# Moving eviction and bias work between the engines and taking the last block apart by tile, in an attention and channel-mix layer

### What does this kernel compute?

```python
# x: (16, 2048, 1024)
def attn(x, w_in, b_in, w_out, b_out):                 # 16 heads of 64
    q, k, v = jnp.split((x @ w_in.T + b_in).reshape(b, l, 16, -1), 3, axis=-1)
    att = jnp.einsum('blhd,bmhd->blmh', q, k) * 0.125
    att = jax.nn.softmax(att, axis=2)
    opt = jnp.einsum('blmh,blhd->blhd', att, v).reshape(b, l, d)
    return opt @ w_out.T + b_out

def ffn(x, W_r, W_k, W_v, mu_r, mu_k):
    x_prev = x shifted by one token, zeros first
    xr = mu_r * x + (1.0 - mu_r) * x_prev
    xk = mu_k * x + (1.0 - mu_k) * x_prev
    return sigmoid(xr @ W_r.T) * (square(relu(xk @ W_k.T)) @ W_v.T)

x = x + attn(layernorm(x))
x = x + ffn(layernorm(x))
```

### What was edited?

- The score rows go from three to four places; the fourth is the `x_ln` buffer, which the second sequence's first norm has left by the second block (`row_place`, `row_free`).
- The bias of V and O is added on TensorE: one more matmul per group with three rows of ones against three bf16 parts of the bias (`bias3`). They replace the `rows` tile, VectorE's add of V's bias and GpSimd's `xb`.
- ScalarE copies the sums of V, of O (but for the last block's last tile) and of the first half of G out of PSUM. GpSimd then adds O to x, and for G's first half multiplies by tanh, and adds the two products. G's second half and the last tile of O stay on VectorE.
- The token shift (`mixk`, `mixr`) stands behind O's groups with `mixr` tile by tile, R waits for its own tile, and R and G stand in runs of four.
- The last block is scored tile by tile. Its `alpha`, V, the products with V, and O of three tiles stand between its scores; what is left follows in `last_stages`. F is made in two parts there (384 and 128 columns), and four weight halves are loaded into score rows that have come free.
- The conversions of the weights to bf16 stand a little differently in the first blocks.

```diff
 
 def pair_no(w, d, lt):
-    return 32 * w + 4 * d + lt
+    return 32 * w + (4 * d + lt if w < 7 else 8 * lt + d)
+
+
+def pair_of(p):
+
+    w, i = p // 32, p % 32
+    return (w, i // 4, i % 4) if w < 7 else (w, i % 8, i // 8)
...
+def last_block(put):
+
+    for half in range(2):
+        for lt in range(4):
+            put(18 + 4 * half + lt, "grp", "V", 7, half, lt)
+    for lt in range(3):
+        put((20, 36, 52)[lt], "alpha", 7, lt)
+        put((36, 38, 53)[lt], "vmul", 7, lt)
     for lt in range(4):
-        put(56 + lt, "xload", w, lt)
-        put(60 + lt, "xb", w, lt)
-    return at
+        put(50 + lt, "xload", 7, lt)
+    for lt in range(3):
+        for half in range(2):
+            put(54 + 2 * lt + half, "grp", "O", 7, half, lt)
+        put(57 + 2 * lt, "ln2", 7, lt)
+        if lt < 2:
+            put(59 + 2 * lt, "norm", "ln2", 7, lt)
+    put(62, "mixk", 7, 0)
...
+def last_stages(add):
+
+    add(("norm", "ln2", 7, 2))
+    add(("alpha", 7, 3))
+    add(("vmul", 7, 3))
+    add(("mixr", 7, 0))
+    add(("mixk", 7, 2))
+    add(("mixk", 7, 1))
+    for half in range(2):
+        add(("grp", "O", 7, half, 3))
+    add(("grp", "R", 7, 0, 0))
+    add(("ln2", 7, 3))
+    add(("norm", "ln2", 7, 3))
+    add(("mixr", 7, 1))
+    add(("mixr", 7, 2))
+    add(("mixk", 7, 3))
+    add(("mixr", 7, 3))
+    add(("grp", "R", 7, 1, 0))
+    for part in range(2):
+        for c in range(8):
+            add(("grp", "F", 7, c, part))
+    for lt in range(1, 4):
+        for half in range(2):
+            add(("grp", "R", 7, half, lt))
+    for half in range(2):
+        for lt in range(4):
+            add(("grp", "G", 7, half, lt))
...
-    turn = {0: 20, 1: 20, 3: 24, 7: 19}.get(w, 15)
+    turn = {0: 20, 1: 20, 3: 24}.get(w, 18)
     for lt in range(4):
-        put(max(turn, 15 + 2 * lt) if w < 7 else 21, "mixk", w, lt)
+        put(max(turn, 15 + 2 * lt), "mixk", w, lt)
+    if w == 6:
+        late = -1
     for lt in range(4):
-        put(max(turn, 22), "mixr", w, lt)
+        put(27 + late + 2 * lt, "mixr", w, lt)
     for c in range(8):
         put(30 + late + c, "grp", "F", w, c, 0)
     for half in range(2):
         for lt in range(4):
-            put(38 + late + 8 * half + 2 * lt, "grp", "R", w, half, lt)
-            put(39 + late + 8 * half + 2 * lt, "grp", "G", w, half, lt)
+            put(38 + late + 8 * half + lt, "grp", "R", w, half, lt)
+            put(42 + late + 8 * half + lt, "grp", "G", w, half, lt)
...
+
+
+def row_place(r):
+
+    if r < 64:
+        return r % 3
+    return (3, 1, 2, 0)[r % 4] if r < 496 else (1, 2, 0)[(r - 496) % 3]
+
...
+def row_of(loc):
+
+    i = (3, row_place(509), row_place(510), row_place(511))[loc - 3]
+    return i, max(r for r in range(512) if row_place(r) == i)
 
...
+        if item == ("score", 251, 0):
+            out.append(("wload", at_row[3]))
+        if item == ("vmul", 7, 3):
+            out.append(("wload", at_row[4]))
+            out.append(("wload", at_row[5]))
+        if item == ("norm", "ln2", 7, 3):
+            out.append(("wload", at_row[6]))
             out.append(("wload", len(loads) - 1))
         if item[0] == "grp":
             g += 1
             for n in by_group.get(g, []):
...
+    for r in range(512):
+        row_free[r] = last_row.get(row_place(r), -1)
+        last_row[row_place(r)] = r
...
                 elif what == "F":
-                    e.wait_ge(s_xk, 8 * (a + 1))
+                    e.wait_ge(s_xk, 60)
+                    e.wait_ge(s_xk7, 2 * (c + 1))
+                elif what == "R" and (a < 7 or c < 2):
+                    e.wait_ge(s_xr, 8 * a + 2 * c + 2)
                 elif what == "R":
-                    e.wait_ge(s_xr, 8 * (a + 1))
+                    e.wait_ge(s_xr7, 2 * (c - 1))
...
-                po = pacc[g % 2][:, :]
+                f0, f1 = f_cols(a, c) if what == "F" else (0, 512)
+                po = pacc[g % 2][:, 0:f1 - f0]
+                if what in ("V", "O"):
+                    if g == gno[("V", 0, 0, 0)]:
+                        e.wait_ge(s_bias, 16)
+                        e.wait_ge(s_ini, 3)
+                    bc = (0 if what == "V" else 1024) + b * 512
+                    e.matmul(po, ones3[0:3, :], bias3[0:3, bc:bc + 512], start=True, stop=False)
                 for m in range(8):
                     if what in ("K", "Q"):
...
+                        if row_free[r] >= 0:
+                            e.wait_ge(s_exp, row_free[r] + 1)
+                        elif r >= 64:
+                            e.wait_ge(s_norm, 32)
...
-                    e.wait_ge(*ev(gno[("O", w, 1, lt)]))
+                    if w < 7 or lt < 3:
+                        e.wait_ge(s_oa, 8 * w + 2 * lt + 2)
+                    else:
+                        e.wait_ge(*ev(gno[("O", w, 0, lt)]))
+                        e.wait_ge(*ev(gno[("O", w, 1, lt)]))
                     src = xr_[lt]
...
+            elif kind == "alpha" and item[1] == 7:
+                lt = item[2]
+                e.wait_ge(s_exp, 448 + 16 * (lt + 1))
+                if lt == 0:
+                    e.wait_ge(s_vp, 48)
+                zo = 64 + 16 * lt
+                e.reciprocal(rz[:, 16 * lt:16 * lt + 16], zb[:, zo:zo + 16]).then_inc(s_al, 1)
+                e.wait_ge(s_al, 14 + 2 * lt + 1)
+                e.tensor_tensor(alpha[:, zo:zo + 16], zb[:, zo:zo + 16], rz[:, 16 * lt:16 * lt + 16],
+                                op=OP.mult).then_inc(s_al, 1)
...
-                if what == "V":
-                    k = 4 * b + c
-                    if k >= 4:
-                        e.wait_ge(s_vp, 8 * a + k - 3)
-                    elif a > 0:
-                        e.wait_ge(s_fin, 8 * a)
-                    e.wait_ge(s_grp, g + 1)
-                    if a == 0 and k == 0:
-                        e.wait_ge(s_bias, 16)
-                    e.tensor_tensor(tb(k % 4), pacc[g % 2][:, :], bv[:, b * 512:(b + 1) * 512],
-                                    op=OP.add).then_inc(BF[g % 2], 1)
-                elif what == "O":
-                    e.wait_ge(s_xb, 4 * a + c + 1)
+                if what == "O" and a == 7 and c == 3:
+                    e.wait_ge(s_x[x_cnt[("xload", a, c)][0]], 16 * x_cnt[("xload", a, c)][1])
                     e.wait_ge(s_grp, g + 1)
                     xh = xr_[c][:, b * 512:(b + 1) * 512]
                     e.tensor_tensor(xh, pacc[g % 2][:, :], xh, op=OP.add).then_inc(BF[g % 2], 1)
-                elif what == "G":
+                elif what == "G" and (b == 1 or a == 7):
                     k = 4 * b + c
                     e.wait_ge(*ev(gno[("R", a, b, c)]))
                     e.wait_ge(s_grp, g + 1)
-                    e.scalar_tensor_tensor(tb(k % 4), tb(k % 4), 1.0, pacc[g % 2][:, :],
+                    t = tr(k) if a < 7 else v7(k)
+                    e.scalar_tensor_tensor(t, t, 1.0, pacc[g % 2][:, :],
                                            op0=OP.add, op1=OP.mult).then_inc(BF[g % 2], 1)
+                    if a == 7:
+                        e.wait_ge(*ev(g))
+                        xh = xr_[c][:, b * 512:(b + 1) * 512]
+                        e.tensor_tensor(xh, t, xh, op=OP.add).then_inc(s_fin7, 1)
 
...
+                elif what == "V":
+                    k = 4 * b + c
+                    if a == 7:
+                        e.wait_ge(s_sc, 512)
+                    elif k >= 4:
+                        e.wait_ge(s_vp, 8 * a + k - 3)
+                    elif a > 0:
+                        e.wait_ge(s_fin, 8 * a)
+                    e.wait_ge(s_grp, g + 1)
+                    e.activation(tb(k % 4) if a < 7 else v7(k), pacc[g % 2][:, :], AF.Copy).then_inc(BF[g % 2], 1)
+                elif what == "O" and (a < 7 or c < 3):
+                    k = 2 * c + b
+                    if k < 2 and a == 7:
+                        e.wait_ge(s_fin, 56)
+                    elif k < 2:
                         e.wait_ge(s_vp, 8 * (a + 1))
                     else:
-                        e.wait_ge(s_ka, 8 * a + b - 1)
+                        e.wait_ge(s_oa, 8 * a + k - 1)
                     e.wait_ge(s_grp, g + 1)
-                    e.activation(tb(b % 2), pacc[g % 2][:, :], AF.Relu, scale=RT_HALF).then_inc(BF[g % 2], 1)
+                    e.activation(tb(k % 2), pacc[g % 2][:, :], AF.Copy).then_inc(BF[g % 2], 1)
...
+                elif what == "G" and b == 0 and a < 7:
+                    n = 4 * a + c
+                    if n >= 2:
+                        e.wait_ge(s_gu, n - 1)
+                    e.wait_ge(s_grp, g + 1)
...
-            elif kind == "xb":
+            elif kind == "vmul" and item[2] < 3:
                 _, w, lt = item
-                i, cnt = x_cnt[("xload", w, lt)]
-                e.wait_ge(s_x[i], 16 * cnt)
...
+                elif what == "O" and (a < 7 or c < 3):
+                    if b == 0:
+                        e.wait_ge(s_x[x_cnt[("xload", a, c)][0]], 16 * x_cnt[("xload", a, c)][1])
```

(82 more changed lines are left out.)

230 lines of the change are left out of this document (153 added, 77 removed).

### What does the profiler show before the change?

The page is one execution under the profiler, slowest core; times in us unless marked ns, Lnnn a source line. Parts: engine busy times, 40 slices in busy tenths (PEclk is TensorE's granted clock), DMA queues, the critical chain, the costliest instruction groups (busy, mean ns, idle before and its releaser), DMA issues.

```text
span 1693.7 us, 24312 instructions; the slowest of 8 cores (1672.1 to 1693.7 us)
## 1 busy us (share of the span) xinstructions
PE 1249.9 (74%) x5760; PEld 412.3 (24%) x5760; DVE 1465.1 (87%) x2496; ACT 1259.9 (74%) x1353; POOL 669.4 (40%) x730
## 2 busy tenths in 40 slices
PE   4667686768886887578887787668874987578558
PEld 2212121212221222122222222112220322122123
DVE  5799986978999799999998689999999989998771
ACT  5789895767878787788879678688867887787511
POOL 3111122482317523572316624472329322662424
PEclk9888798979997998879999899769985998779779
DMA  8869369752544144412742144413442253212442
GB/s 232 189 148 191 69 155 168 147 121 106 195 105 118 63 182 125 104 32 107 220 109 82 57 144 153 114 32 112 165 103 69 83 192 100 75 50 98 165 111 100
DMA packets 155815, 207.15 MB, mean 122 GB/s; under 512 B 122720, under 2 KB 122720, under 8 KB 142688
## 3 DMA queue, kind: packets, MB, share of 16 engines
q1 hardware_dynamic: 154144, 186.73, 36.3%
q0 software_dynamic: 1536, 18.88, 7.7%
HBM read 172.02 MB, written 37.75 MB: 124 GB/s over the span
## 4 chain that ended last, share of the span: by engine, by line
issue 36%; DVE 22%; PE 18%; ACT 10%; DMA 5%; POOL 5%; SPq 2%; DVEq 1%; POOLq 0%; ACTq 0%
PE pacc L520 13%; ACT srow L643 8%; DVE srow L538 7%; DVE srow L542 5%; PE sg L464 5%; DMA wbuf<-wscr 3%; DVE x_r L622 2%; DVE tmp L627 2%; DVE st L557 2%; DVE st L558 2%; DVE tmp L616 1%; DMA optT<-opb 1%; POOL xkT L771 1%; SPq L867 1%; POOL optT L813 1%
## 5 line engine op out<-in xcount | busy, mean ns | idle before, releaser
L643 ACT ACTIVATE srow<-srow,nm 128x2048 f32<-128x2048 f32 x512 | 1021.7, 1996 | 270.6 <-DVE srow L542 269.0
L538 DVE TENSOR_SCALAR_CACHE_REDUCE srow<-sg 128x1024 f32<-128x1024 f32 x512 | 619.6, 1221 | 94.5 <-PE sg L464 46.9
L542 DVE TENSOR_SCALAR_CACHE_REDUCE srow<-sg,nm 128x1024 f32<-128x1024 f32 x512 | 640.6, 1280 | 51.6 <-PE sg L464 51.1
L464 PE MATMUL sg<-kb,qb 64*128 64x512 bf16 x2048 | 357.6, 429 | 308.5 <-DVE srow L542 189.0
L520 PE MATMUL pacc<-wbuf,optT 128*128 128x512 bf16 x992 | 259.4, 410 | 41.5 <-DMA wbuf<-wscr 27.2
L464 PEld LDWEIGHTS sg<-kb,qb 64*128 64x128 bf16 x2048 | 68.6, 96 | 574.5 <-issue 574.5
L520 PE MATMUL pacc<-hT,wbuf 128*128 128x512 bf16 x768 | 195.5, 400 | 7.1 <-ACT kb L679 4.4
L520 PE MATMUL pacc<-xkT,wbuf 128*128 128x512 bf16 x608 | 162.3, 417 | 43.8 <-ACT tmp L694 23.0
L819 POOL TENSOR_TENSOR x_r<-tmp,x_r 128x512 f32<-128x512 f32 x64 | 81.4, 1273 | 275.7 <-DVE tmp L627 275.7
L736 POOL TENSOR_SCALAR rs_t<-mv 128x1 f32<-128x1 f32 x64 | 14.3, 223 | 337.0 <-DVE mv L560 336.0
L520 PEld LDWEIGHTS pacc<-wbuf,optT 128*128 128x128 bf16 x992 | 93.8, 103 | 203.1 <-issue 125.5
(11 more groups left out here) (63 smaller groups left out, 1028.9 us busy)
## 6 DMA issues: line engine op xcount, KB each, us to landing
wbuf<-wscr SPq DMA_DIRECT2D x94, 1024.0 KB, 5.8
x_r<-x_in SPq DMA_DIRECT2D x50, 512.0 KB, 7.2
out_tm<-x_r SPq DMA_DIRECT2D x64, 256.0 KB, 2.1
wscr<-wpk POOLq DMA_DIRECT2D x14, 1024.0 KB, 12.2
hscr<-kb SPq DMA_DIRECT2D x24, 256.0 KB, 9.5
x_ln<-x_in SPq DMA_DIRECT2D x8, 512.0 KB, 15.7
srow<-x_in SPq DMA_DIRECT2D x6, 512.0 KB, 17.5
wbuf<-wpk POOLq DMA_DIRECT2D x2, 1024.0 KB, 15.9
```

The source lines that it names most:

```text
L464: mm = e.matmul(sg[(2 * n + ab) % 3][:, h * 512:(h + 1) * 512], qb[r0:r0 + 64, qo:qo + 128], kb[r0:r0 + 64, ko + h * 512:ko + (h + 1) * 51 ...
L538: e.tensor_scalar(s_rows(r, 0), src, 1.0, BIG, op0=OP.mult, op1=OP.min, accum_out=col).then_inc(s_row, 1)
L542: e.tensor_scalar(s_rows(r, 1), src, 1.0, nm[:, (r % 4) * 2:(r % 4) * 2 + 1], op0=OP.mult, op1=OP.min, accum_out=col).then_inc(s_row, 1)
L643: e.activation(srow[:, o:o + 2048], srow[:, o:o + 2048], AF.Exp, bias=nm[:, (r % 4) * 2 + 1:(r % 4) * 2 + 2], scale=-1.0, accum_out=zb[:, ...
```

### How long did it take before?

| what | value |
|---|---|
| time, median of 3 runs | 1694.11 us (1691.69 to 1718.93) |
| the profiled execution's own time | 1695.19 us |
| its span, slowest core | 1693.7 us (cores 1672.1 to 1693.7) |
| mean granted TensorE clock of the cores | 0.873 to 0.881 |
| busy: TensorE, VectorE, ScalarE, GpSimd | 1249.9, 1465.1, 1259.9, 669.4 us |
| VectorE busy, 1000 to 1400 us | 373.3 of 400 us |
| last exponential ends | about 1595 us |

### What did the forecast say?

VectorE was taken to set the pace, with three nearly equal engines after the change. From 1694 us, 60 off in the blocks and 30 off in the tail gave 1604, stated as 1603 us, range 1565 to 1645.

### Did it help?

Change in run time: -7.1%.

The changed kernel takes 1579.69 us (1576.29 to 1581.41), against 1702.09 us (1691.69 to 1718.93) before in all its runs. The ratio is 0.929, with a 95% interval of 0.922 to 0.937. So it is faster by 7.1 per cent, and the 1603 us that were predicted had 1565 to 1645 as their range.

What follows compares the result with a forecast made beforehand.

Steps and rivals of the forecast that it cites:

- VectorE sets the pace before: Where the change acts: VectorE busy 1465 of 1694 us, 93 per cent from 1000 to 1400 us; ScalarE at 80 per cent.
- 92 us off VectorE make 60 off the time, as three nearly equal engines wait for each other: Blocks of scores: 154 evictions at 0.6 us leave VectorE; blocks go from 187 to 177 to 180 us, about 60 off.
- A fourth row takes away most of the 39 us of waits on exponentials: Score rows: a fourth place removes most of the 39 us for which first halves wait on exponentials.
- Behind the last exponential 30 us go: Tail: V and three quarters of O move into the last block, the rest is tiled; 98 us become 65 to 70.
- 128 bias matmuls cost TensorE some 30 us and nothing of the time: TensorE: gains 128 bias matmuls, estimated at some 30 us, with no term of their own in the forecast sum.
- The way to the other side: ScalarE's evictions wait for GpSimd's 1.27 us sums, delaying exponentials; blocks 187 to 191 us, about 1700 in all; slower 0.03.

### Why was the prediction right in size, and what its cause left out?

**The main cause.** The time fell by 7.1 per cent, from 1693.7 to 1576.4 us on the slowest cores of the profiled executions, and 83 of these 117 us came from blocks 1 to 6 of the eight blocks of scores (numbered 0 to 7). There moving 154 evictions off VectorE and putting the order of the FFN's work right belong together. With both put back the kernel took 1673.1 us, with the order alone put back 1675.7, with the evictions alone put back 1622.3, and with neither 1575.7. So under the old order the moved evictions are worth nothing (in blocks 1 to 6 they cost 12 us), and under the new one 46.6 us. The order is worth 51 us with the evictions on VectorE and 100 us with them on ScalarE. The rest is the last block taken apart by tile: the stretch behind the last exponential fell from 98.2 to 65.3 us. All four runs, and the others told below, have plain DMAs in place of the transposing ones, which by itself changed the time by less than 0.3 per cent.

**VectorE sets the pace before.** Right. It was busy 93 per cent of the stretch from 1000 to 1400 us and 87 per cent of the whole, and is busy 10 to 11 us less in each of blocks 1 to 6. Its busy time fell to 1388 us and ScalarE's rose to 1329, where 1370 and 1350 had been worked out. (A pair without evictions takes VectorE some 4.7 us in the timeline and not 4.85; the sum doesn't rest on it.)

**92 us off VectorE make 60 off the time, as three nearly equal engines wait for each other.** This step failed, though its sum was near. The length of the blocks after the change came out: 177 to 182 us in blocks 1 to 6 and 186 in block 7, where 177 to 180 had been predicted. But each was taken to have lasted 187 us before, and blocks 1, 2 and 4 had lasted 209.6, 191.1 and 198.6, so that blocks 1 to 7 gave 84 us and not 60. And the evictions alone brought 46.6 us and could bring none under the old order. The order was given no price at all. Two things in it counted.

- With R and G alternating, a half of G's weights is needed 5.3 us after its place in the weight buffer has come free, when R's fourth group ends, and it takes 5.2 to 6.0 us to land in five of six blocks. With R and G in runs of four it is needed 20 us after. Put back alone, the alternating order cost 52 us, with 7 us or more of idle VectorE at this point in each of six blocks. The kernel before had the same order and smaller waits:

```profile
769.94 10.92 SPq L899 DMA_DIRECT2D out_tm<-x_r  x3
781.02 0.82 SPq L851 DMA_DIRECT2D wbuf<-wscr  x2
...
776.77 1.90 PE L520 MATMUL pacc<-wbuf,xrT 128*128 128x512 bf16 x8
...
786.96 1.89 PE L520 MATMUL pacc<-wbuf,optT 128*128 128x512 bf16 x8 [2.45 <-DMA wbuf<-wscr]
...
789.58 1.23 DVE L538 TENSOR_SCALAR_CACHE_REDUCE srow<-sg 128x1024 f32<-128x1024 f32 x1 [1.69 <-PE sg L464]
```

  There the wait cost 2.45 us of TensorE and 1.7 us of VectorE. What made it longer is mostly the queue of SyncE, in which the load stands behind the store of a result tile. With VectorE evicting G, GpSimd has one add to do for that tile, and the load goes out 2.3 us after its place came free (778.7 to 781.0 us). With G's first half on ScalarE, GpSimd has three operations to do, and the load goes out 4.8 us after. Worked out from the timelines for the last five of the six blocks:

```
                                   place free    place free   TensorE
                                   to load out   to needed    waits
the kernel before                  2.3           5.8 to 6.0   2.0 to 3.8
evictions and order put back       2.3 to 2.7    5.8          2.3 to 3.7
order alone put back               4.8 to 5.1    5.3          5.3 to 8.0
R and G alternating alone          4.8 to 5.1    5.3          5.0 to 5.8
```

  So of some 3 us more at each wait, about 2.5 come from the later store, and 0.5 from TensorE, which arrives earlier behind a lighter VectorE. The Trainium skill, in Perfetto Trace Analysis, section Identifying Performance Opportunities (Optimization Strategy), says of "the same gap repeating for a stretch of the kernel" on the engine that should be saturated that it can mean that there is not enough buffer space for the next tile. The trace agrees that such a gap has one cause, as VectorE stands for 17.8, 7.5, 7.8, 7.1, 7.2 and 7.0 us at this point in six blocks with the alternating order (in the first the load took 16.3 us to land). It agrees in part on which: the load can't go out before a place is free, but it also stands 4.8 us in a queue behind that. Here no buffer was added; another order did it.

- The token shift stood in GpSimd's queue in one run, in front of the squares that F's evictions wait for. In block 1 of the kernel before ScalarE stood 8.2 us behind it, and VectorE 8.4 us behind ScalarE, for lack of a free score row:

```profile
365.85 2.27 POOL L783 TENSOR_TENSOR xrT<-tmp,h2T 128x512 bf16<-128x512 f32 x2
...
370.47 0.60 ACT L694 ACTIVATE tmp<-pacc 128x512 f32<-128x512 f32 x1 [8.16 <-POOL optT L813]
...
373.17 1.22 DVE L538 TENSOR_SCALAR_CACHE_REDUCE srow<-sg 128x1024 f32<-128x1024 f32 x1 [8.41 <-ACT srow L643]
```

  Stalls of 6.6 and 8.2 us stand in blocks 2 and 4 of that trace too. They were in view beforehand: with the one of block 1 they are 23 of the 38.9 us for which first halves waited on exponentials. Once GpSimd adds O to x, a token shift among these adds makes VectorE's norm wait 5.0 to 6.3 us at a time. Put back alone, the old place cost 44 us: three blocks with two such waits each, and three in which VectorE stood for 8.4 to 9.2 us while GpSimd finished the token shift in front of the squares.

**A fourth row takes away most of the 39 us of waits on exponentials.** The waits went, to 3.7 us, but only in part for the row: with three rows and all else changed the kernel takes 7.6 us more, and the waits are 22.4 us. Put in alone, without the new order, the row was not tried.

**Behind the last exponential 30 us go.** Right: 33 by the traces. With the last block alone put back the kernel took 39.5 us more, but there the last block's O and first half of G pass through ScalarE and GpSimd in the tail, which makes it 10.6 us longer than it had been before the change. What was not foreseen is that this block would stay at 186 us, since V and O came into it just as its evictions became cheaper.

**128 bias matmuls cost TensorE some 30 us and nothing of the time.** They show 51.2 us busy, with pipelined neighbours. This was not tried by itself. It is only bounded: with evictions and order both put back, blocks 1 to 6 take 1158.2 us together on the slowest core, and as much in the kernel before. By the median of the eight cores it is 1156.0 against 1149.6. What differs is the bias matmuls in place of the bias adds, the fourth row, the plain DMAs and the places of the weight conversions, so these together bring nothing there and may cost some 6 us.

**The way to the other side.** It had been told as evictions on ScalarE that wait for GpSimd's sums and hold up exponentials, with blocks that stay at 187 us or grow to 191. With the old order and the moved evictions this came about and more: blocks 1 to 6 took 192 to 201 us. GpSimd's sums were part of it, but through the stores in SyncE's queue, the weights behind them and VectorE's norm, and not through held-up exponentials. That the change ended well was decided by where it put the groups.

### What carries over to other kernels?

- Work taken off the pacing engine and given to others lengthens waits elsewhere or uncovers them, and their owner may be a queue with much idle time. Look for the stalls that repeat once per block and price the order of the queues beside the work that moves.
- When a weight buffer has one place more than there are matrices in use, run the matrices in turns of several groups, so that one load has the other matrix's groups to hide behind: here that made 5 us between a free place and its next use into 20.
- Look at what stands in front of a load in the queue that issues it. Here a store that waited for a GpSimd sum held the next weights for 4.8 us of the 5.3 that there were. A load put ahead of that store was not tried.
- Before a sum goes to an engine with idle time, see what stands in front of it in that engine's queue and who waits for the sum next: 1.3 us of work became 6 us of waiting.

### What did the runs show of the hardware?

The weight wait costs more than its length. With R and G alternating alone, stage by stage in the columns stretch, length, busy PE, PEld, DVE, ACT and POOL, granted clock, DMA share, GB/s:

```profile
740.00:759.20 19.20, 18.50 (x94) 6.49 (x96) 17.94 (x31) 18.79 (x24) 11.78 (x10) 1.00 0.10 39
759.20:765.50 6.30, 0.52 (x4) 0.05 (x5) 3.21 (x6) 6.30 (x7) 3.76 (x3) 0.92 0.80 278
765.50:769.00 3.50, 3.49 (x8) 1.02 (x8) 0.00 (x0) 0.45 (x2) 0.00 (x0) 0.50 0.64 250
769.00:772.50 3.50, 3.50 (x15) 1.02 (x16) 2.27 (x4) 0.00 (x0) 0.29 (x1) 0.66 0.00 0
772.50:790.00 17.50, 16.68 (x85) 5.76 (x84) 17.43 (x30) 14.37 (x16) 4.79 (x4) 1.00 0.35 115
```

TensorE ran at full clock (2.4 GHz), waited 5.8 us, and came back at half (1.2 GHz): the next eight matmuls took 3.57 us instead of 1.90. That is 1.7 us on top of the wait, which VectorE's 7.8 us of idle time contain. Behind the wait of 2.45 us in the kernel before, the next eight took 1.89 us. The Trainium skill, in TensorE: Matmul & The Clock Gate, section What's actually happening, has the clock go by how busy the engine has been of late. The trace agrees: 1.00 before the wait, 0.50 behind it.

The plain DMAs in place of the transposing ones changed the time by less than 0.3 per cent (1575.7 against 1579.7 us).
